# Transposes of the projection inputs moved from TensorE to SBUF-to-SBUF DMA, with a new order of work and a new map of PSUM banks

## The diff under test

Rows are now split into fp16 halves before they are transposed. ScalarE copies the fp32 rows to a high half in SBUF, VectorE subtracts to make the low half beside it, and one DMA from the SP queue transposes both halves (128 x 1024 fp16) from SBUF to SBUF. The quantised bf16 rows (128 x 512) are transposed by such a DMA too. That is six transposing DMAs a chunk. The six groups of TensorE transposes, the two ScalarE copies of the quantised rows, and the banks of these steps are gone. `ORDER`, `BANK` and the register counts are new throughout. `u_tmp` has a buffer of its own, as `cross_k` now holds the halves of the third branch until they are transposed.

```diff
-ORDER = [("ld_x", 0), ("y_e", 4), ("na_st", 0), ("s0_e", 1), ...
+ORDER = [("nf1_st", 4), ("xTb_h", 3), ("wo1", 2), ("xTb_l", 3), ("qk3", 1), ("s0", 1), ("wo_e", 2), ("kt0", 1),
+         ("nf1_rs", 4), ("qk3_e", 1), ("xTb_t", 3), ("nf1_ap", 4), ("nf0_st", 2), ("kt0_e", 1), ("v0", 1),
+         ("kt1", 1), ("v0_e", 1), ("v1", 1), ("kb", 3), ("ld_x", 0), ("nf1_q", 4), ("na_st", 0), ("s0_e", 1),
+         ("nf0_rs", 2), ("ub_a", 4), ("na_rs", 0), ("na_ap", 0), ("gb", 3), ("qb", 3), ("rnd1", 4),
+         ("xTa_h", 0), ("nf0_ap", 2), ("kt1_e", 1), ("kb_e", 3), ("gb_e", 3), ("s1", 1), ("gb_s", 3),
+         ("v1_e", 1), ("so0", 1), ("xTa_l", 0), ("so1", 1), ("nf0_q", 2), ("x2l", 3), ("kb_a", 3), ("o0", 1),
+         ("gb_k", 3), ("s1_e", 1), ("o0_e", 1), ("u1", 1), ("u0", 1), ("rnd0", 2), ("o1", 1), ("kr", 3),
+         ("qb_e", 3), ("vb", 3), ("qT1_t", 4), ("qb_a", 3), ("aT0_h", 1), ("aT0_l", 1), ("kr_e", 3), ("kT", 3),
+         ("xTa_t", 0), ("xhb", 3), ("o1_e", 1), ("u0_e", 1), ("qr", 3), ("u1_e", 1), ("kT_e", 3), ("aT1_h", 1),
+         ("qT0_t", 2), ("qk0", 0), ("qr_e", 3), ("sb", 3), ("ys", 3), ("vb_e", 3), ("aT1_l", 1), ("qk1", 0),
+         ("qk0_e", 0), ("sb_e1", 3), ("mm1", 4), ("mm0", 2), ("ub", 3), ("sb_e0", 3), ("mm1_e", 4),
+         ("mm0_e", 2), ("mm1_a", 4), ("yb", 3), ("mm0_a", 2), ("ld_t", 2), ("y_e", 3), ("qk2", 0), ("aT0_t", 1),
+         ("ub_e", 3), ("out", 3), ("qk1_e", 0), ("wo0", 1), ("qk2_e", 0), ("aT1_t", 1), ("nb_st", 2),
+         ("bias", 1), ("nb_rs", 2), ("out_e", 3), ("no_st", 3), ("no_rs", 3), ("no_ap", 3), ("no_f", 3),
+         ("st_o", 4), ("nb_ap", 2)]
...
-        xaT_hi = sb("xaT_hi", [P, 2, KD, P], F16)
-        xaT_lo = sb("xaT_lo", [P, 2, KD, P], F16)
+        xa_split = sb("xa_split", [P, 2, D], F16)
+        xaT = sb("xaT", [P, 2, 2 * KD, P], F16)
...
+            def transpose(n, to, src):
+
+                sp.sem_inc(transposes_begun, 1)
+                sp.dma_start_transpose(to, src).then_inc(turned_over[n], 16)
+
+            def xTa_t(c):
+                c.wait(split["xTa"], c.count())
+                transpose("xTa", xaT[:, c.par, :, :], xa_split[:, :, :].rearrange("p s d -> p (s d)"))
...
+            def qT_t(w):
+                def step(c):
+                    c.wait(quantised[w], c.count())
+                    transpose(f"qT{w}", xqT[w][:, :, :], xq[w][:, :])
+                return step
...
-            def xTa(c):
-                bank, f = c.take("xTa")
-                c.wait(xhat["a"], c.count())
-                transposes(bank, lambda k: xna[:, tile(k)], KD, ident[:, :]).then_inc(f, 1)
+            def lies(c, n):
+                c.wait(turned_over[n], c.count(each=16))
...
             def qk_(i):
                 def step(c):
                     bank, f = c.take(f"qk{i}")
-                    c.done("xTa")
+                    lies(c, "xTa")
...
             def xTa_h(c):
-                bank, _ = c.read("xTa")
+                c.wait(xhat["a"], c.count())
+
+                c.wait(turned_over["xTa"], c.count(1, each=16))
                 c.filled("v1", 2)
                 c.filled("qk3", 2)
-                nc.scalar.activation(xaT_hi[:, c.par, :, :], four(bank), ACT.Copy).then_inc(hi_done["xTa"], 1)
+                nc.scalar.activation(xa_split[:, 0, :], xna[:, :], ACT.Copy).then_inc(hi_done["xTa"], 1)
...
-            def qT_e(w):
-                def step(c):
-                    bank, e = c.read(f"qT{w}")
-                    c.filled(f"mm{w}", 1)
-                    nc.scalar.activation(xqT[w][:, :, :].rearrange("p k t -> p (k t)"), bank[:, 0:256].bitcast(BF16),
-                                         ACT.Copy).then_inc(e, 1)
-                return step
...
-            def xTa_l(c):
-                bank, e = c.read("xTa")
-                c.wait(hi_done["xTa"], c.count())
-                nc.vector.tensor_tensor(xaT_lo[:, c.par, :, :], four(bank), xaT_hi[:, c.par, :, :], ALU.subtract)\
-                    .then_inc(e, 1)
+            def rest(n, src, halves):
+                def step(c):
+                    c.wait(hi_done[n], c.count())
+                    nc.vector.tensor_tensor(halves[:, 1, :], src, halves[:, 0, :], ALU.subtract).then_inc(split[n], 1)
+                return step
```

More of the change, by code:

```diff
@@ L38 @@
 MAGIC = 1.5 * 2.0 ** 23
-ORDER = [("ld_x", 0), ("y_e", 4), ("na_st", 0), ("s0_e", 1), ("na_rs", 0), ("na_ap", 0), ("nf0_ap", 2), ("kt0", 1),
-         ("out", 4), ("ld_t", 3), ("nb_rs", 3), ("kt0_e", 1), ("kt1", 1), ("v1", 1), ("out_e", 4), ("no_st", 4),
[12 rows of a table removed]
-         ("ub_e", 3)]
+ORDER = [("nf1_st", 4), ("xTb_h", 3), ("wo1", 2), ("xTb_l", 3), ("qk3", 1), ("s0", 1), ("wo_e", 2), ("kt0", 1),
[3 rows of a table added]
+         ("xTa_h", 0), ("nf0_ap", 2), ("kt1_e", 1), ("kb_e", 3), ("gb_e", 3), ("s1", 1), ("gb_s", 3),
[8 rows of a table added]
+         ("bias", 1), ("nb_rs", 2), ("out_e", 3), ("no_st", 3), ("no_rs", 3), ("no_ap", 3), ("no_f", 3),
+         ("st_o", 4), ("nb_ap", 2)]
 LAG = dict(ORDER)
@@ L60 @@
 MAX_LAG = max(LAG.values())
-BANK = {"xTa": 2, "v0": 7, "v1": 1, "qk0": 2, "qk1": 5, "qk2": 6, "qk3": 2, "kt0": 6, "s0a": 2, "s0b": 3, "o0a": 4,
[3 rows of a table removed]
+BANK = {"v0": 7, "v1": 1, "qk0": 2, "qk1": 4, "qk2": 6, "qk3": 1, "kt0": 6, "s0a": 2, "s0b": 3, "o0a": 4, "o0b": 5,
+        "u0": 0, "kt1": 0, "s1a": 3, "s1b": 0, "o1a": 6, "o1b": 7, "u1": 1, "wo": 0, "mm0": 0, "qb": 2, "kb": 6,
+        "vb": 4, "gb": 7, "qr": 5, "kr": 3, "sb0": 6, "sb1": 7, "sb2": 0, "sb3": 1, "y0": 3, "y1": 5, "ub": 1,
+        "out": 7, "mm1": 2}
 BANKS = 8
@@ L82 @@
 COUNTS = {
-    "SP": [(2, -3), (2, -2), (6, 0), (6, 3), (8, -2), (8, 2)],
-    "POOL": [(2, -4), (2, -3), (2, -2), (2, -1), (2, 0), (2, 1), (2, 2), (10, -8), (10, -5), (10, -3),
[9 rows of a table removed]
-    "ACT": [(2, -3), (2, -2), (2, -1), (2, 0), (6, 2), (6, 5), (8, -5), (8, -4), (8, -1), (8, 0), (8, 1),
[3 rows of a table removed]
-    "DVE": [(2, -3), (2, -2), (2, -1), (2, 0), (2, 1), (2, 2), (4, -1), (4, 0), (4, 1), (4, 2), (6, 0),
[6 rows of a table removed]
+    "SP": [(2, -3), (2, -2), (2, -1), (2, 0), (2, 1), (2, 2), (10, -2), (10, 3), (12, -6), (12, 0)],
+    "POOL": [(2, -4), (2, -3), (2, -2), (2, -1), (2, 0), (2, 1), (2, 2), (6, -4), (6, -1), (8, -3), (8, -1),
[8 rows of a table added]
+    "ACT": [(2, -3), (2, -2), (2, -1), (2, 0), (2, 1), (2, 2), (6, -6), (6, -4), (6, -3), (6, -2), (6, -1),
[3 rows of a table added]
+    "DVE": [(2, -3), (2, -2), (2, -1), (2, 0), (2, 1), (2, 2), (4, -1), (4, 0), (4, 1), (4, 2), (6, -3),
[5 rows of a table added]
 }
@@ L212, in hybrid_kernel @@
         ident = sb("ident", [P, P])
-        ident_b = sb("ident_b", [P, P], BF16)
         causal = sb("causal", [P, P])
@@ L223, in hybrid_kernel @@
         own_head = sb("own_head", [P, 2 * DB])
+        u_tmp = sb("u_tmp", [P, 2, 2 * DB])
         odd_even = sb("odd_even", [P, 2])
@@ L246, in hybrid_kernel @@
         xnb = sb("xnb", [P, D])
-        xT_hi = sb("xT_hi", [P, KD, P], F16)
-        xT_lo = sb("xT_lo", [P, KD, P], F16)
+        xbT = sb("xbT", [P, 2 * KD, P], F16)
         turn_q = sb("turn_q", [P, 2, 2, P])
@@ L279, in hybrid_kernel @@
         sc = [part(4096 + 1024 * g, 2, 4, P) for g in range(2)]
-        aT_hi = [part(4096 + 1024 * g, 256).bitcast(F16).rearrange("p (k t) -> p k t", k=4) for g in range(2)]
-        aT_lo = [part(4352 + 1024 * g, 256).bitcast(F16).rearrange("p (k t) -> p k t", k=4) for g in range(2)]
+        aT = [part(4096 + 1024 * g, 512).bitcast(F16).rearrange("p (k t) -> p k t", k=8) for g in range(2)]
+        a_split = [part(4608 + 1024 * g, 512).bitcast(F16).rearrange("p (s d) -> p s d", s=2) for g in range(2)]
         scb = part(6144, 4, 4, P)
@@ L286, in hybrid_kernel @@
         yT = turn_q[:, :, :, :].rearrange("p j e t -> p (j e) t")
-        u_tmp = cross_k[:, 0, 0, :].rearrange("p (j f) -> p j f", j=2)
+        xb_split = cross_k[:, :, :, :].rearrange("p j e t -> p (j e t)").bitcast(F16).rearrange("p (s d) -> p s d", s=2)
         stage = [work[:, 0:4096], work[:, 4096:8192]]
@@ L307, in hybrid_kernel @@
         empty = [sem(f"bank{i}_empty") for i in range(BANKS)]
-        hi_done = {n: sem(f"hi_done_{n}") for n in ("xTa", "aT0", "aT1", "xTb")}
+        HALVED = ("xTa", "aT0", "aT1", "xTb")
+        hi_done = {n: sem(f"hi_done_{n}") for n in HALVED}
+        split = {n: sem(f"split_{n}") for n in HALVED}
+        turned_over = {n: sem(f"transposed_{n}") for n in HALVED + ("qT0", "qT1")}
+        transposes_begun = sem("transposes_begun")
         stat = {n: sem(f"stats_{n}") for n in NORMS}
@@ L432, in st_o, with aT_t, xTb_t @@
                 sp.dma_start(at(out, c), xf1[:, c.par, :]).then_inc(out_free[c.par], 16)
-            run(sp, "SP", dict(ld_x=ld_x, ld_t=ld_t, st_o=st_o))
+            def transpose(n, to, src):
[4 more added lines that the diff above has]
+                transpose("xTa", xaT[:, c.par, :, :], xa_split[:, :, :].rearrange("p s d -> p (s d)"))
+            def aT_t(g):
```

(107 more changed lines are left out.)

## What the kernel has to compute

```python
def _L0_attn_a_ref(x, Wq, Wk, Wv, Wo, bo):      # 16 heads of 64, causal linear attention
    q = _split_heads(x @ Wq); k = _split_heads(x @ Wk); v = _split_heads(x @ Wv)
    q = jax.nn.relu(q) + EPS
    k = jax.nn.relu(k) + EPS
    k_cumsum = jnp.cumsum(k, axis=2)
    context = jnp.cumsum(jnp.einsum('bhnd,bhne->bhnde', k, v), axis=2)
    D_inv = 1.0 / jnp.einsum('bhnd,bhnd->bhn', k_cumsum, q)
    attn = jnp.einsum('bhnd,bhnde,bhn->bhne', q, context, D_inv)
    attn = attn.transpose(0, 2, 1, 3).reshape(b, n, H * DH)
    return attn @ Wo + bo

def _L0_attn_b_ref(x, ...):                     # 16 heads of 32, rank 16, gated and decayed state
    q = (x @ q_w.T).reshape(b, t, h, d)         # k, v likewise; rope on q and k
    q_r = jnp.einsum('bthd,hrd->bthr', q, Wq)   # k_r likewise
    g = jax.nn.sigmoid((x @ g_w.T + g_b).reshape(b, t, h, r))
    ...
        M = M * decay + jnp.einsum('bhr,bhd->bhrd', g_t * k_t * scale, v_t)
        y = jnp.einsum('bhr,bhrd->bhd', q_t, M)
    ...
    out = Y @ out_w.T + out_b                   # then x + out and a layer norm

def _L0_ffn_ref(lhs, rhs):                      # int8 rows by int8 columns
    q_lhs = jnp.clip(jnp.round(lhs / lhs_scale), -INT8_MAX, INT8_MAX).astype(jnp.int8)
    q_rhs = jnp.clip(jnp.round(rhs / rhs_scale), -INT8_MAX, INT8_MAX).astype(jnp.int8)
    acc = jax.lax.dot_general(q_lhs, q_rhs, ...)
    return acc.astype(jnp.float32) * lhs_scale * rhs_scale

x = x + _L0_attn_a_ref(_layernorm(x, axis=-1), ...)
x = x + _L0_ffn_ref(_layernorm(x, axis=-1), L0_ffn_rhs)
x = x + _L0_attn_b_ref(_layernorm(x, axis=-1), ...)
x = x + _L0_ffn_ref(_layernorm(x, axis=-1), L0_ffn_rhs)
```

## Where the time went without the edit

| | us |
|---|---|
| median of three runs | 3379.43 |
| profiled execution, its own time | 3381.18 |
| profiled execution, span | 3379.4 |
| TensorE matmul busy (share of the span) | 3246.2 (96%) |
| TensorE weight loads busy | 2501.6 (74%) |
| VectorE busy | 2061.3 (61%) |
| GpSimd busy | 950.9 (28%) |
| ScalarE busy | 633.2 (19%) |

### Profiler output for the unedited kernel

One profiled execution on the slowest core, in us unless ns is written; L12 is line 12 of the kernel. 1 busy time (PEld: TensorE's weight loads), 2 busy tenths in 40 slices (PEclk: granted clock), 3 DMA queues, 4 the chain that ended last, 5 costly groups with the idle time before them and its releaser, 6 DMA issues.

```text
span 3379.4 us, 106860 instructions
## 1 busy us (share of the span) xinstructions
PE 3246.2 (96%) x45778; PEld 2501.6 (74%) x45778; DVE 2061.3 (61%) x4675; ACT 633.2 (19%) x1176; POOL 950.9 (28%) x1372
## 2 busy tenths in 40 slices
PE   1699999999999999999999999999999999999996
PEld 1577777777777777777777777777777777777774
DVE  7556666665665666666665665666666566566664
ACT  2111111211111211111111111111111111121111
POOL 0023223223223223323323322322322322332333
PEclk9999999999999999999999999999999999999997
DMA  4100000000000000000000000000000000000000
GB/s 158 35 13 14 15 19 19 11 19 19 10 19 19 10 19 19 14 16 19 14 16 19 14 16 19 17 13 19 19 10 19 19 10 19 19 14 16 19 13 13
DMA packets 43821, 68.00 MB, mean 20 GB/s; under 512 B 13344, under 2 KB 21664, under 8 KB 43424
## 3 DMA queue, kind: packets, MB, share of 16 engines
q1 hardware_dynamic: 43424, 61.62, 5.7%
HBM read 44.83 MB, written 16.78 MB: 18 GB/s over the span
## 4 chain that ended last, share of the span: by engine, by line
PE 95%; DVE 3%; issue 1%; ACT 1%; DMA 0%; POOL 0%; POOLq 0%; DVEq 0%; SPq 0%; ACTq 0%
PE bank L572 19%; PE bank L574 19%; PE bank L573 19%; PE bank L539 7%; PE bank L833 7%; PE bank L635 4%; PE bank L661 4%; PE bank L718 3%; PE bank L787 2%; PE bank L648 2%; PE bank L766 2%; PE bank L675 2%; PE bank L757 2%; PE bank L810 2%; PE bank L797 1%; DVE absmax L1017 1%
## 5 line engine op out<-in xcount | busy, mean ns | idle before, releaser
L572 PE MATMUL bank<-xaT_hi,wq_hi 128*128 128x128 f16 x2048 | 357.4, 219 | 1.6 <-DVE xaT_lo L1093 1.6
L572 PE MATMUL bank<-xaT_hi,wk_hi 128*128 128x128 f16 x2048 | 357.3, 219 | 0.0
L573 PE MATMUL bank<-xaT_lo,wk_hi 128*128 128x128 f16 x2048 | 357.3, 219 | 0.0
L573 PE MATMUL bank<-xaT_lo,wq_hi 128*128 128x128 f16 x2048 | 357.3, 219 | 0.0
L574 PE MATMUL bank<-xaT_hi,wq_lo 128*128 128x128 f16 x2048 | 357.3, 219 | 0.0
L574 PE MATMUL bank<-xaT_hi,wk_lo 128*128 128x128 f16 x2048 | 357.3, 219 | 0.0
L1115 DVE TENSOR_TENSOR work<-bank,causal 128x512 f32<-128x512 f32 x256 | 165.0, 686 | 176.1 <-PE bank L635 176.0
L1249 DVE TENSOR_TENSOR work<-bank,causal 128x512 f32<-128x512 f32 x256 | 159.1, 684 | 167.1 <-PE bank L787 167.1
L504 POOL TENSOR_TENSOR turn_k<-turn_k,cross_k 128x512 f32<-128x512 f32 x64 | 81.7, 1277 | 572.7 <-DVE cross_k L1223 572.7
L477 POOL TENSOR_TENSOR var_eps_f<-mean_var_f,eps 128x1 f32<-128x1 f32 x128 | 24.6, 192 | 763.3 <-DVE mean_var_f L1074 763.3
L833 PE MATMUL bank<-wout,turn_q 128*128 128x512 f32 x512 | 233.2, 598 | 1.9 <-ACT turn_q L943 1.9
(11 more groups left out here) (211 smaller groups left out, 8885.7 us busy)
## 6 DMA issues: line engine op xcount, KB each, us to landing
xin<-in_L_attn_a_x SPq DMA_DIRECT2D x64, 256.0 KB, 2.5
out<-xf SPq DMA_DIRECT2D x64, 256.0 KB, 2.0
table<-in_tables SPq DMA_DIRECT2D x64, 192.5 KB, 2.5
work<-in_L_attn_a_Wq SPq DMA_DIRECT2D x1, 2048.0 KB, 7.8
work<-in_L_attn_a_Wk SPq DMA_DIRECT2D x1, 2048.0 KB, 14.5
work<-in_L_attn_a_Wv SPq DMA_DIRECT2D x1, 2048.0 KB, 7.7
work<-in_L_attn_a_Wo SPq DMA_DIRECT2D x1, 2048.0 KB, 8.1
work<-in_L_attn_b_q_w SPq DMA_DIRECT2D x1, 1024.0 KB, 4.8
```

Of the source, the lines that this page charges most:

```text
L572: nc.tensor.matmul(o, a[0], b[0], start=first, stop=False)
L573: nc.tensor.matmul(o, a[0], b[1], start=False, stop=False)
```

## Measured

Faster: a run takes 4.0% less time than it did.

| | before | after |
|---|---|---|
| median, us | 3379.44 (3378.21 to 3379.45, 4 runs) | 3245.39 (3244.64 to 3246.3, 4 runs) |
| ratio | | 0.9604, 95% interval 0.9588 to 0.9621 |
| profiled execution, span | 3379.4 | 3242.9 |
| one slot of the loop | 50.20 | 48.16 |

The time of a slot is the distance between the stores of the output in the trace: 47 slots in 2359.5 us before, 21 in 1011.45 us after. The difference of 2.04 us, times 64, is 130.5 us of the 134 us.

What follows compares the result with a forecast made beforehand. The prediction took TensorE to bound the kernel: 3379 - 141 us of removed transposes = 3238 us with the DMAs fully hidden, plus a few us for waits at the ends, likeliest 3242 us, range 3220 to 3420 us.

Steps and rivals of the forecast that it cites:

- TensorE bounds the loop: In the 64 slots of about 50 us, TensorE hardly waits; it is busy 96% of the span.
- what leaves it leaves the time: In the loop, TensorE time removed should come off the kernel's time: 141 us over 64 chunks.
- The price of the transposes: On TensorE, four fp32 groups of 0.44 us and two bf16 groups of 0.22 us: 2.2 us a chunk, 141 us.
- the DMAs would be hidden: In each slot, six transposing DMAs take under 30 of 48 us, landing several us of matmuls before their first readers.
- about 90% of a copy's rate: For the transposing DMAs, the skill's rate relative to a plain copy, which no run had yet shown.
- waits at the start and the end: Where the pipeline isn't full, a few us were left on top of 3238 us.
- ScalarE and VectorE stayed off the path: At 19% and 61% busy, these engines lose two copies, keep the rest and stay off the path.
- The strongest way to a slower kernel: On one DMA queue, six transposes take 52 us a slot, over TensorE's 48; about 3500 us; chance of slower 0.21.

## Afterwards

### Why the prediction was right, and where it was off

The kernel fell from 3379.4 to 3245.4 us. The main cause is the time that TensorE spent on transposes. TensorE bounds the kernel before and after, busy 96% of the span in both, and its busy time fell by 137.7 us. With the 24 transposes of a chunk put back on TensorE and everything else of the change kept, the kernel took 3385.9 us, so the whole gain went. With three quarters of them left out of the old kernel and no other part of the change, at an unchanged number of instructions, it took 3287.7 us, so 92 us of the 134 were there at once. With the same transposes left out and nothing in their place it took 3325.6 us, of which 48.3 us are a gap in the loop that the last section describes.

That TensorE bounds the loop and that what leaves it leaves the time was right. The slot of the loop went from 50.20 to 48.16 us, and 64 slots make 130.5 us of it.

The price of the transposes, 2.2 us a chunk and 141 us in all from one fp32 group of 0.44 us and one bf16 group of 0.22 us, is the term that was mis-sized, by 8%: 2.04 us a slot was measured. Two errors lie under it. Where they stood, the removed groups were somewhat dearer than the one picked for the sum: in every slot one fp32 group stands 0.53 us and another 0.49 us ahead of what follows it, and all six held 2.35 us a slot. Against that, the new list gives 0.31 us back. A group of query and key products (`qk` or `qb`) is now sometimes followed by products on 64 or 32 rows of the array, and that step takes 0.15 us where it took 0.06 us before. Over two slots, the last-pass matmuls of `wk` hold 3.95 us instead of 3.57, those of `wbq` 1.97 instead of 1.79, and the quantised products 3.64 instead of 3.45, so 0.37 us a slot. Smaller rises elsewhere (0.12 us a slot) and falls in the last passes of `wo` and `wv` (0.19 us a slot) make the balance. The kernel with the transposes put back agrees: its transposes, at other places in the list, cost 2.19 us a slot, its other groups hold what they hold in the kernel after, and its slot is 50.36 us, 0.16 us longer than the old list's. That the number of rows is what makes these steps longer is read from the timelines, and no run changed one of them alone.

That the DMAs would be hidden, with a landing of up to twice the 2.5 us of a plain load, was right with room to spare. They land in 2.5 to 3.6 us in the median and 5.0 us at most, at least 5.0 us ahead of their readers between 500 and 2900 us, and TensorE waits for none in the steady loop. With a second transposing DMA ahead of each one, the slot was 48.20 us and the total rose by 8.6 us only; four waits at the two ends grew by 8.4 us. "Advanced Engine Details and Errata" of the Trainium skill, under X-Bar Transpose, has transposing DMAs at about 90% of a copy's rate. By the time to landing the trace is near that or slower, 2.8 to 3.6 us for 256 KB beside 2.6 us for a plain load, which is 93% to 72%. By the share of the DMA engines it is further off, as the last section shows.

The prediction added about 4 us for waits at the start and the end. Those waits did grow, by 7 us: 50.1 us on transposing DMAs, after 43 us on the operands of the TensorE transposes and of the first products. But the time outside the 64 slots did not grow with them. It fell by about 3.5 us, the part of the 134 us that the slots do not explain; that the filling and the draining have fewer transposes too would account for it, and was not measured apart. That 3242 us came within 4 us of the result is thus partly luck, as a price 10 us too high was for the most part made good by the ends.

ScalarE and VectorE stayed off the path, as said, but VectorE did not keep what it had. It was busy 118 us more, most of it in two instructions a chunk: the one that writes the normalised rows `xna` takes 1.32 us instead of 0.54, and the subtraction for their low half 1.59 us instead of 0.69. Why was not tested, and TensorE waited for neither in the loop.

The strongest way to a slower kernel, a slot set by the queue of transposes, did not happen, since one of 256 KB takes a third of the 10 us that it needed. It exists, though: with three more transposes chained ahead of each, a slot took 62.45 us and the kernel 4213 us. The transposes and the waits between them filled 56.4 us of it. A queue that works in order also stands still before operands that are not ready, 3.5 us a slot here, and the other issues on it took the rest.

### What to carry to other kernels

Where one engine is busy all the time, price what is taken from it by the distance between starts in its own timeline, over all groups and with their neighbours, and allow for new junctions, which here took back 0.31 of 2.35 us. When the work moves to a DMA queue, ask two things: whether each landing fits between issue and first reader, and whether the whole chain on that queue, with its waits in order, fits the period. When a loop body changes its number of instructions, look for a gap at its first instruction before giving lost time to data.

### What was not expected of the hardware

With three of every four transposes left out of the kernel before, the loop body was shorter by 36 TensorE instructions a slot. It lost about 1.9 us at its first instruction in 26 of the loop's 27 passes, 48.3 us in all, and 36 semaphore increments a slot in their place removed the gap. The time went from 3325.6 to 3287.7 us, which is 38 us and not 48, and one step in each slot was 0.24 us longer with the increments. Neither the kernel before nor the kernel after has such a gap. "Runtime: NRT & Kernel Launch" of the Trainium skill, under Instruction fetch mechanics, says that a taken branch to code outside the fetched window has to wait for that code. The gap's place agrees with this, and so does that it went away without any change to data or banks, but no run here shows where the code lay, or tells its place from a change in how far the queue runs ahead.

The transposing DMAs are quick but not light. Between 1000 and 2000 us the windows of the kernels before and after read as follows: length, busy time and count of each engine, granted clock, busy share of the DMA engines, GB/s.

```profile
1000.00:2000.00 1000.00, 1000.00 (x14269) 771.93 (x14267) 614.74 (x1417) 188.57 (x359) 294.10 (x420) 1.00 0.05 16
```

```profile
1000.00:2000.00 1000.00, 1000.00 (x14355) 762.29 (x14353) 683.69 (x1481) 175.71 (x334) 327.08 (x436) 1.00 0.25 44
```

Plain transfers hold 5% of the DMA engines' time for 16 GB/s, and the transposes add 20% for 28 GB/s, which is more than twice as much for a byte. Issuing one keeps SP's queue 1.2 us, where a plain one takes 0.35 us.
